# Four graph layers on one core: node tables made earlier, a strip loaded first, layer 3's last step in chunks of four blocks

## The chip, the cores and the metric

The kernel runs on one core of a Trainium2 chip. The metric is the device time of one execution in microseconds; three runs of the kernel before took 11522.8, 11523.45 and 11529.24 us, median 11523.45 us.

The engines are TensorE (PE, matrix products; its weight loads are listed apart as PEld), VectorE (DVE), ScalarE (ACT), GpSimd (POOL) and SyncE (SP). SP issues most of the DMAs; POOL issues the indirect ones, which gather or scatter one row per partition. SBUF is the on-chip memory with 128 partitions, PSUM the one into which PE writes. The engines run side by side and are held in order by semaphores only.

## The reference

A graph of 6250 nodes with 48 features each and 206250 directed edges goes through four layers. After each one the result is added to the features and normalized over the 48 features (mean and variance):

```python
x = _layernorm(x + L0(x))   # Chebyshev polynomials of the graph, 16 terms
x = _layernorm(x + L1(x))   # messages gated by a small network over 40 edge features
x = _layernorm(x + L2(x))   # messages by relation (8 relations), two products each
x = _layernorm(x + L3(x))   # normalized neighbour sum, one 48x48 product, relu
```

Layer 0 needs, for each of 15 steps, the product of the scaled adjacency matrix with a table of 6250x48. Layer 1 needs for each edge, beside its features, data of both its nodes: `h[dst]`, `node_mult[dst]` and embeddings of the node types. The gate gets the term

```python
ei = emb[atom_z[src]]; ej = emb[atom_z[dst]]
adapt_logit = jnp.sum(ei * (ej @ adaptW.T), axis=-1, keepdims=True)
```

Layer 3 ends with `out = relu(h @ W.T + b)`, where `h` is the sum over the neighbours, normalized by both degrees.

## The kernel before

The nodes are padded to 49 blocks of 128 (`NB = 49`, `P = 128`); a table of node features is a tile of 128 partitions by 49 blocks by 48 features, 2352 elements per partition. The kernel is a row of stages. Each one (`stage`) ends with clearing its semaphores and a barrier of all engines, so that no instruction of a stage overlaps one of the next. The order in time is:

- `sort_edges` sorts the edges by their nodes and scatters records into device memory.
- `pair_tables` works out which pairs of edge tile and block of nodes meet (a chain of short DVE operations with five products of PE in between), stores these tables and loads them again in the form in which the engines read them. Beside it PE and ACT compute `x @ weights[k]` for all 16 terms of layer 0: for each of 49 blocks a transpose (L660) and two products (L670), which ACT copies out; a store of seven blocks follows each seventh block. PE waits for all 16 loads of `w_y` (L811), which SP issues first.
- `build_counts` builds the adjacency matrix as counts, once in f32 and once as narrow strips in fp8, one strip of 128 x 6272 bytes (784 KB) for each of 49 blocks.
- `layer0` runs the 15 passes. A pass multiplies the 49 strips with the table, split in three bf16 parts (L1183). SP loads strips into seven buffers `cbuf` (L1136), and for each group of seven strips the rows `xw_b` of the next term (L1141). Its list begins with `term` (L1171) and `b0` (L1173), then reads `many` and branches (the other branch is for multigraphs and is not taken here), and then comes the first group: `load_xw` waits for DVE to release the buffer (`s_xw_free`), and the seven strips are queued behind it. DVE at the same time waits for `term`, scales it and splits it (L1258 to L1262); PE may start when that is done and strip 0 has landed.
- A second stage of `layer0`, "out0", normalizes the result and builds what layer 1 gathers from: `u_table`, 6272 rows of 81 floats (48 of the features times `mult`, then `mult`, then 32 of the embedding times `adaptW`). For that SP loads `emb`, `embT`, `adapt`, `kind` and `mult`; PE multiplies; DVE copies the result into `emb` (L1387); ACT stores the whole as `z_table`; POOL gathers one row for each node, 49 indirect DMAs (L1367); DVE copies the second half into `u_rows` (L1398) and splits the first half into three bf16 parts `e_parts` (L1403, L1405). SP stores `u_rows` (L1359) when all three pieces are there, and waits for the landing.
- `layer1_edges`, `end_of_layer1`, `table_of_layer2`, `layer2_edges` and `end_of_layer2` follow. `table_of_layer2` works in chunks of four blocks: four transposes (L1923), four products with 512 columns (L1928), sixteen of 96x96 (L1936).
- `layer3` loads the strips once more, sums the neighbours, normalizes, and in its last step goes block by block: DVE copies the block of `agg` to `hc` (L2204), PE transposes it (L2185), ACT copies the transpose to `hT` (L2194), PE multiplies it with `wt` (L2187), DVE adds the bias (L2206). Two buffers of each exist, but the order on DVE is copy, wait for the product, add, then the next copy. The normalization and the store of the output follow.

Of the kernel before, what the change touches and what calls it, by code (L numbers as in the profile page):

```python
# [15 lines left out]
P = 128  # L16
N = 6250
D = 48
# [87 lines left out]
def gnn_kernel(nc, h, out):  # L106
# [14 lines left out]
    with ctx:  # L121
# [19 lines left out]

        edges2 = lane[:, :, 1:2].rearrange("p t o -> p (t o)"), r_row, weight, place2, sorted2

        with ExitStack() as c1:
# [7 lines left out]
            doff = sb("doff", [P, KB * P], F32, c1)  # L152
            pair_tables(nc, h, sb, (cnt, start1, ends, lower, ones), block_of, eye, tabs, doff, dram, x_sb, xw, passed)
            build_counts(nc, sb, tabs, doff, sorted1, counts, strips8, outdeg, many, edges2, passed)

        with ExitStack() as c6:
            e_parts = sb("e_parts", [P, NB, 3 * EM], BF16, c6)
            layer0(nc, h, sb, strips8, strip32, many, xw, x_sb, outdeg, eye, passed, edges2, z_table, u_table, e_parts)
# [436 lines left out]
def pair_tables(nc, h, sb, tables, block_of, eye, tabs, doff, dram, x_sb, xw, passed):  # L595
# [12 lines left out]
    with stage(nc, "pairs") as (sem, c1):  # L608
# [9 lines left out]
        under = tab("under_p", KB * P)  # L618
        tile_no = tab("tile_no_p", NT)
# [5 lines left out]
        picked = sb("picked_p", [P, KB, JB], F32, c1)  # L625
# [7 lines left out]
        CB, HK = 7, K // 2  # L633
        w_y = sb("w_y", [D, K, D], F32, c1)
# [8 lines left out]
        with nc.Block() as block:  # L643
            @block.gpsimd
            def _(pool):
# [4 lines left out]
                count(tile_no[:, :], [[1, NT]], 0)  # L650
                count(pair_no[:, :], [[1, KB * P]], 0)
                count(k_col[:, :], [[P, KB]], 1)
                count(col_no[:, :], [[1, JB]], 0)

            @block.tensor
            def _(pe):
# [17 lines left out]
                def ended_before(n):  # L674
# [3 lines left out]
                    mm.then_inc(s_mat, 1)  # L678
                pe.wait_ge(s_tab, 1)
# [47 lines left out]
            def _(dve):  # L727
                step = in_order(dve, s_chain)
                dve.wait_ge(s_iota, 5)
                v = nc.vector  # L730
                step(v.memset(quad[:, :, :], 0.0))
# [15 lines left out]
                for n in range(2):  # L747
                    step(v.tensor_scalar(ended[n][:, :], tile_no[:, :], ends[:, n:n + 1], None, ALU.is_ge))
# [9 lines left out]
                step(v.tensor_scalar(under[:, :], pair_no[:, :], re[:, :], None, ALU.is_lt))  # L758
                step(v.scalar_tensor_tensor(row_of[:, :], pair_no[:, :], rs[:, :], under[:, :], ALU.is_ge, ALU.mult))
# [23 lines left out]
                step(v.tensor_tensor(picked[:, :, :], got[:, :, JB:2 * JB], cmp[:, :, :], ALU.mult))  # L783
                step(v.tensor_reduce(shift[:, :], picked[:, :, :], AX.X, ALU.add))
# [299 lines left out]
def layer0(nc, h, sb, strips8, strip32, many, xw, x_sb, outdeg, eye, passed, edges2, z_table, u_table, e_parts):  # L1084
# [9 lines left out]
    with stage(nc, "cheb") as (sem, c4):  # L1094
# [30 lines left out]
        with nc.Block() as block:  # L1125
            @block.sync
            def _(sp):
# [16 lines left out]

                def group(k, rr, p, first):
                    load_xw(k, rr, p)
                    for u in range(U):
                        load((k - 1) * NB, rr, u, first)

                def wide_group(k, rr, p, first):  # L1150
                    load_xw(k, rr, p)
                    n = ((k - 1) * NGR + rr) * U
                    if first:
                        load_wide(0, 0, True)
# [16 lines left out]
                sp.dma_start(term[:, 0, :, :].rearrange("p b o -> p (b o)"),  # L1171
                             xw[0:1, :, :, :].rearrange("k p b o -> p (k b o)")).then_inc(s_last, 16)
                sp.dma_start(b0[:, :], h["b0"]).then_inc(s_b0, 16)  # L1173
# [1161 lines left out]
```

## Time and profile before

| what | us |
|---|---|
| median of the runs | 11523.45 |
| profiled execution | 11519.9 |
| its span, first to last instruction | 11518.1 |
| PE busy | 8430.3 (73%) |
| POOL busy | 6861.9 (60%) |
| DVE busy | 5654.7 (49%) |
| ACT busy | 2455.6 (21%) |

The profile is of one execution. Busy time is the time in which an engine worked on an instruction; waiting, branching and the issuing of DMAs are not in it. An f32 matrix product is listed as two records of PE and two of PEld. The span leaves out what lies before the first and behind the last instruction, 1.8 us here. In the views below, L1183 is line 1183 of the kernel, a queue such as SPq is the engine's list of DMA issues, and "[2.84 <-PE acc L2086]" behind an instruction says how long its engine had been idle before it and what ended that. A granted clock of 1.00 is 2.4 GHz, one of 0.50 is 1.2 GHz.

### The profile page before, as it was taken

The numbers are of one execution on the slowest core, as the hardware profiler recorded it, in microseconds if no ns is written. First come the engines' busy times: TensorE is split into PE (matmuls) and PEld (weight loads), VectorE is DVE, ScalarE is ACT, GpSimd is POOL, SyncE is SP. The second block draws the span as 40 slices with busy tenths as digits, with TensorE's granted clock in tenths as the row PEclk, the third lists the DMA queues.
The fourth block names the chain that finished last, engine by engine and source line by source line (L and its number), as shares of the span: only waits on it lengthen the run. The fifth ranks groups of instructions, "written<-read, shape, count | busy, mean of one in ns | idle before, by whom it ended". The sixth has DMA issues, their size and how long they took to land. (4 is left out here: it accounts for less than half of the span.)

```text
span 11518.1 us, 243360 instructions
## 1 busy us (share of the span) xinstructions
PE 8430.3 (73%) x66830; PEld 6947.6 (60%) x66831; DVE 5654.7 (49%) x21570; ACT 2455.6 (21%) x7474; POOL 6861.9 (60%) x7283
## 2 busy tenths in 40 slices
PE   5888888875555559999999879999997533333336
PEld 4666666631111129999999868888885433333336
DVE  8444444427787862222222256666665233443342
ACT  1333333324444420000000022222221000000000
POOL 2777777712222237777776467777773377777750
PEclk9999999996666669999999955555555555555557
DMA  4111111124444348888888622222222111111123
GB/s 166 32 32 32 32 32 32 32 91 149 145 150 150 122 141 271 269 268 265 266 267 267 210 52 51 51 51 51 51 51 36 34 21 21 21 21 21 21 44 113
DMA packets 839154, 1189.23 MB, mean 103 GB/s; under 512 B 448557, under 2 KB 664510, under 8 KB 831886
## 3 DMA queue, kind: packets, MB, share of 16 engines
q1 hardware_dynamic: 289330, 786.78, 21.6%
q0 software_dynamic: 211744, 150.26, 7.4%
q10 hardware_dynamic: 337854, 249.12, 7.2%
q8 instruction: 149, 2.44, 0.1%
q14 instruction: 77, 0.63, 0.0%
HBM read 878.67 MB, written 306.90 MB: 103 GB/s over the span
## 5 line engine op out<-in xcount | busy, mean ns | idle before, releaser
L1183 PE MATMUL acc<-parts,cbuf 128*128 128x144 bf16 x36015 | 2263.7, 227 | 60.9 <-DMA cbuf<-strips 37.3
L1183 PEld LDWEIGHTS acc<-parts,cbuf 128*128 128x128 fp8e4 x36015 | 2262.6, 98 | 62.0 <-issue 62.0
L300 POOL DMA_INDIRECT sorted<-record_s,row_s x1616 | 1638.1, 1014 | 704.6 <-issue 701.9
L2251 POOL DMA_INDIRECT sorted<-record2c,row2c x1616 | 1571.2, 972 | 667.3 <-issue 524.3
L1410 POOL DMA_INDIRECT got<-r_table,ring x1668 | 1586.9, 951 | 511.9 <-issue 474.3
L1410 POOL DMA_INDIRECT got<-u_table,ring x1668 | 1581.4, 948 | 514.7 <-issue 390.0
L1786 PE MATMUL sum<-got,onehot 128*128 128x48 f32 x3336 | 800.8, 415 | 1316.7 <-issue 964.9
L1786 PEld LDWEIGHTS sum<-got,onehot 128*128 128x128 f32 x3336 | 742.8, 328 | 1374.7 <-issue 1009.0
L915 PE MATMUL acc_b<-at_dst,at_src 128*128 128x512 bf16 x2272 | 903.6, 558 | 774.7 <-DVE at_dst L1019 358.5
L992 POOL CAST narrow_b<-wide_b 128x512 fp8e4<-128x512 f32 (+1 forms) x637 | 416.2, 655 | 1266.8 <-ACT wide_b L949 1264.6
L915 PEld LDWEIGHTS acc_b<-at_dst,at_src 128*128 128x128 bf16 x2272 | 281.7, 124 | 1397.0 <-issue 1367.9
L1019 DVE TENSOR_SCALAR at_dst<-lanes_b,doff,ends_b 128x512 bf16<-128x512 f16 x2272 | 973.0, 428 | 0.0
L1300 DVE TENSOR_REDUCE y<-acc 128x192 f32<-128x576 f32 x210 | 133.6, 678 | 1628.0 <-PE acc L1183 1628.0
L1018 DVE TENSOR_SCALAR at_src<-lanes_b,ends_b 128x128 bf16<-128x128 f16 x2272 | 678.1, 298 | 355.0 <-issue 225.3
L407 PE MATMUL found<-nxt_s,hotT_s 49*128 49x98 f32 x3232 | 816.4, 431 | 0.0
L1819 DVE TENSOR_TENSOR agg<-agg,sum 128x48 f32 x1668 | 339.8, 204 | 912.6 <-PE sum L1786 733.7
L1582 PEld LDWEIGHTS sum_p<-msg,onehot 128*128 128x128 f32 x3336 | 719.1, 316 | 8.4 <-DVE msg L1678 3.6
L407 PEld LDWEIGHTS found<-nxt_s,hotT_s 49*128 49x128 f32 x3232 | 717.2, 324 | 5.9
L1582 PE MATMUL sum_p<-msg,onehot 128*128 128x49 f32 x3336 | 705.9, 383 | 1.6
L519 DVE TENSOR_TENSOR prod_s<-found,hot_s 128x392 f32<-128x392 f32 x404 | 228.8, 566 | 710.8 <-PE found L407 710.8
L949 ACT ACTIVATE wide_b<-acc_b 128x512 f32<-128x512 f32 (+1 forms) x637 | 363.4, 571 | 989.9 <-PE acc_b L915 674.6
L381 PE MATMUL turned_s<-eye_b_s,hot_s 128*98 128x128 bf16 x1620 | 268.8, 320 | 393.5 <-DVE hot_s L460 393.5
(319 smaller groups left out, 12735.4 us busy)
## 6 DMA issues: line engine op xcount, KB each, us to landing
cbuf<-strips SPq DMA_DIRECT2D x784, 784.0 KB
counts<-wide_b ACTq DMA_DIRECT2D x98, 768.0 KB, 3.3
counts<-wide_b ACTq DMA_DIRECT2D x49, 1024.0 KB
strips<-narrow_b ACTq DMA_DIRECT2D x12, 3136.0 KB, 14.3
sorted<-fill_s SPq DMA_DIRECT2D x53, 688.0 KB
rec_b<-sorted SPq DMA_DIRECT2D x106, 344.0 KB
rec<-sorted SPq DMA_DIRECT2D x421, 86.0 KB
record_s<-in_attr ACTq DMA_DIRECT2D x404, 80.0 KB
```

The costliest lines, as they stand in the source:

```text
L300: pool.indirect_dma_start(out=sorted1, out_offset=bass.IndirectOffsetOnAxis(ap=row[:, u, j:j + 1].bitcast(U32), axis=0), in_=record[:, u, ...
L407: mm = nc.tensor.matmul(found[v][:, j * BK:(j + 1) * BK], hotT32[:, v, j * P:(j + 1) * P], nxt[:, u, j, :], start=True, stop=True)
L915: mm = nc.tensor.matmul(acc[:, bass.ds(at[v % 2 * CHUNK + u], BANK)], at_src[:, v, u, :], at_dst[:, v, u, :], start=False, stop=True, skip ...
L949: nc.scalar.activation(wide[:, b * BANK:b * BANK + w], bank(b), ACT.Copy, accum_out=part[:, bass.ds(s, 1), b:b + 1].rearrange("p o b -> p ...
L992: nc.gpsimd.tensor_copy(narrow[:, half, 4 * b:4 * b + n, r * P:(r + 1) * P], wide[:, b * BANK:b * BANK + n * P].rearrange("p (j c) -> p j ...
L1018: nc.vector.tensor_scalar(at_src[:, v, u, :], lanes[:, 0:P], of[:, 1:2], None, ALU.is_equal)
L1019: mark = nc.vector.tensor_scalar(at_dst[:, v, u, :], lanes[:, :], doff[:, bass.ds(c * CHUNK + u, 1)], of[:, 0:1], ALU.add, ALU.is_equal)
L1183: mm = nc.tensor.matmul(of_strip(p, u, 0, W3), cbuf[:, u, s * P:(s + 1) * P], parts[:, slot, s, :], start=(s == 0), stop=(s == NB - 1))
L1410: pool.indirect_dma_start(out=got[:, slot, j, :], out_offset=None, in_=table, in_offset=bass.IndirectOffsetOnAxis(ap=ring[:, ring_slot, j: ...
L1582: mm = nc.tensor.matmul(sum_p[:, j * MW:(j + 1) * MW], onehot[:, u, j, :], msg[:, u % 2, j, :], start=True, stop=True)
L1786: mm = nc.tensor.matmul(sum_p[u % 2][:, j * D:(j + 1) * D], onehot[:, u, j, :], got[:, u, j, :], start=True, stop=True)
L2251: pool.indirect_dma_start(out=self.out, out_offset=bass.IndirectOffsetOnAxis(ap=self.row[:, b, t:t + 1].bitcast(U32), axis=0), in_=self.re ...
```

## The change

Three parts.

1. What "out0" made of the embeddings moves into `pair_tables`: its loads go ahead of those of `w_y` on SP, the product ahead of the others on PE, the copy into `emb` ahead of the table chain on DVE, the store of `z_table` behind `w_y` on SP, the gathers behind the iotas on POOL, and the copies and the three parts behind the table chain on DVE. `e_parts` lives through the whole kernel. `u_table` is written in two DMAs: columns 48 to 80 from `u_rest` at the end of SP's list in `pair_tables`, columns 0 to 47 in "out0". To make room, `tile_no`, `under` and `picked` share other tiles, and `doff` has 2272 columns instead of 4096, with the broadcast that loads it cut alike.
2. In `layer0` SP reads `many` first, then loads strip 0, `term`, `b0`, the six other strips, and `xw_b` last.
3. Layer 3's last step runs over 12 chunks of four blocks and one of one, written out without a loop. PE transposes straight out of `agg`, so `hc` and its copies go.

```diff
@@ pair_tables: gpsimd
-                count(tile_no[:, :], [[1, NT]], 0)
                 count(pair_no[:, :], [[1, KB * P]], 0)
...
+                pool.wait_ge(s_ztab, 16)
+                pool.wait_ge(s_kind, 32)
+                for b in range(NB):
+                    pool.indirect_dma_start(out=of_node[:, b, :], out_offset=None, in_=z_table,
+                                            in_offset=bass.IndirectOffsetOnAxis(ap=kind[:, b:b + 1].bitcast(U32), axis=0)
+                                            ).then_inc(s_node, 16)
@@ pair_tables: tensor
+                pe.wait_ge(s_small, 48)
+                nc.tensor.matmul(ps[0:Z, 0:EM], embT[:, :], adapt[:, :], start=True, stop=True).then_inc(s_adapted, 1)
                 pe.wait_ge(s_tab, 1)
@@ pair_tables: vector
-                dve.wait_ge(s_iota, 5)
                 v = nc.vector
+                dve.wait_ge(s_adapted, 1)
+                v.tensor_copy(emb[:, EM:2 * EM], ps[0:Z, 0:EM]).then_inc(s_emb, 1)
+                dve.wait_ge(s_iota, 4)
...
+                dve.wait_ge(s_kind, 32)
+                dve.wait_ge(s_node, 16 * NB)
+                step(v.tensor_copy(u_rest[:, :, 0:1].rearrange("p b o -> p (b o)"), mult[:, :]))
+                step(v.tensor_copy(u_rest[:, :, 1:1 + EM], of_node[:, :, EM:2 * EM]))
+                dve.sem_inc(s_rest, 1)
+                rest = of_node[:, :, 0:EM]
+                for n in range(3):
+                    part = e_parts[:, :, n * EM:(n + 1) * EM]
+                    step(v.tensor_copy(part, rest))
+                    if n < 2:
+                        step(v.tensor_tensor(rest, rest, part, ALU.subtract))
@@ pair_tables: sync
+                sp.dma_start(emb[:, 0:EM], h["emb"]).then_inc(s_small, 16)
+                sp.dma_start(embT[:, :], h["embT"]).then_inc(s_small, 16)
+                sp.dma_start(adapt[:, :], h["adaptT"]).then_inc(s_small, 16)
+                sp.dma_start(kind[:, :], h["kind"]).then_inc(s_kind, 16)
+                sp.dma_start(mult[:, :], h["mult"]).then_inc(s_kind, 16)
                 for j in range(K):
...
+                sp.wait_ge(s_emb, 1)
+                sp.wait_ge(s_small, 48)
+                sp.dma_start(z_table, emb[:, :]).then_inc(s_ztab, 16)
                 sp.wait_ge(s_tab, 6)
...
-                sp.dma_start(doff[:, :], t_off.to_broadcast([P, KB * P])).then_inc(s_loaded, 16)
+                sp.dma_start(doff[:, :], t_off[:, 0:NCH * CHUNK].to_broadcast([P, NCH * CHUNK])).then_inc(s_loaded, 16)
                 sp.wait_ge(s_loaded, 64)
+                sp.wait_ge(s_rest, 1)
+                sp.dma_start(u_table.rearrange("(b p) f -> p b f", p=P)[:, :, D:UW], u_rest[:, :, :]).then_inc(s_rest, 16)
+                sp.wait_ge(s_rest, 17)
@@ layer0: sync
                 def group(k, rr, p, first):
-                    load_xw(k, rr, p)
+                    if not first:
+                        load_xw(k, rr, p)
                     for u in range(U):
                         load((k - 1) * NB, rr, u, first)
+                        if first and u == 0:
+                            rest_of_first()
+                    if first:
+                        load_xw(k, rr, p)
@@ layer0, stage out0: sync, vector (the rest of what the pair tables now do goes)
+                sp.dma_start(mult[:, :], h["mult"]).then_inc(s_mult, 16)
+                sp.wait_ge(s_rows6, 1)
+                sp.dma_start(u_table.rearrange("(b p) f -> p b f", p=P)[:, :, 0:D], u_rows[:, :, :]).then_inc(s_tab6, 16)
                 sp.wait_ge(s_tab6, 16)
...
-                dve.wait_ge(s_adapted, 1)
-                nc.vector.tensor_copy(emb[:, EM:2 * EM], adapted[0:Z, 0:EM]).then_inc(s_emb, 1)
...
+                dve.wait_ge(s_mult, 16)
+                nc.vector.tensor_tensor(u_rows[:, :, :], x_sb[:, :, :], wide_ap(mult[:, :]), ALU.mult).then_inc(s_rows6, 1)
@@ layer3: tensor
+                def turn(c):
+                    b, n = quads[c]
+                    if c > 1:
+                        pe.wait_ge(s_hT, c - 1)
+                    for j in range(n):
+                        tr = nc.tensor.transpose(acc[c % 2][0:D, j * P:(j + 1) * P], agg[:, b + j, :], eye[:, :])
+                    tr.then_inc(s_tn, 1)
+
+                def times_w(c):
+                    b, n = quads[c]
+                    pe.wait_ge(s_hT, c + 1)
+                    if c > 1:
+                        pe.wait_ge(s_o, c - 1)
+                    for j in range(n):
+                        mm = nc.tensor.matmul(acc[2 + c % 2][:, j * D:(j + 1) * D], hT[:, c % 2, j * P:(j + 1) * P], wt[:, :],
+                                              start=True, stop=True)
+                    mm.then_inc(s_mm, 1)
+                turn(0)
+                for c in range(len(quads)):
+                    if c + 1 < len(quads):
+                        turn(c + 1)
+                    times_w(c)
@@ layer3: scalar, vector
+                for c, (b, n) in enumerate(quads):
+                    act.wait_ge(s_tn, c + 1)
+                    if c > 1:
+                        act.wait_ge(s_mm, c - 1)
+                    nc.scalar.activation(hT[:, c % 2, 0:n * P], acc[c % 2][0:D, 0:n * P], ACT.Copy).then_inc(s_hT, 1)
...
+                for c, (b, n) in enumerate(quads):
+                    dve.wait_ge(s_mm, c + 1)
+                    nc.vector.tensor_tensor(v[:, b:b + n, :], acc[2 + c % 2][:, 0:n * D].rearrange("p (b o) -> p b o", o=D),
+                                            b3[:, :].unsqueeze(1).to_broadcast([P, n, D]), ALU.add).then_inc(s_o, 1)
```

## Rows read from the trace of the kernel before

**Rows 1.** Busy time by stretch: us, each engine's busy us (instructions), granted clock, DMA share, GB/s.
```profile
core 0: us, PE busy (x) PEld busy (x) DVE busy (x) ACT busy (x) POOL busy (x), PEclk, DMA share, GB/s
2359.00:2559.80 200.80, 181.80 (x328) 79.44 (x328) 23.79 (x56) 56.68 (x147) 5.34 (x5) 1.00 0.31 108
...
4255.30:6583.10 2327.80, 2263.70 (x36015) 2262.59 (x36015) 581.48 (x1065) 207.41 (x1618) 1571.24 (x1616) 0.99 0.83 264
6583.10:6677.00 93.90, 0.60 (x2) 0.47 (x2) 24.17 (x17) 0.24 (x1) 52.62 (x49) 0.50 0.30 40
6677.00:8795.00 2118.00, 2043.23 (x10042) 1840.42 (x10042) 1447.56 (x6692) 607.25 (x1261) 1581.61 (x1669) 0.54 0.24 50
...
8840.90:9035.00 194.10, 169.51 (x477) 101.64 (x478) 28.94 (x65) 32.75 (x48) 0.00 (x0) 0.50 0.12 42
...
11388.10:11494.50 106.40, 50.82 (x147) 29.99 (x147) 17.47 (x98) 13.24 (x49) 0.00 (x0) 0.50 0.00 0
```

**Rows 2.** Groups by line in layer 3's last step: busy, mean ns, idle before.
```profile
L2187 PE MATMUL acc<-wt,hT 48*128 48x48 f32 x98 | 32.2, 427 | 17.6 <-ACT hT L2194 17.6
...
L2185 PE MATMUL acc<-eye,hc 128*48 128x128 f32 x49 | 18.6, 380 | 51.4 <-DVE hc L2204 51.4
```

**Rows 3.** Timeline, layer 3's last step: start us, us, instruction, idle before.
```profile
11390.46 0.19 DVE L2204 COPY hc<-agg 128x48 f32 x1 [2.85 <-DMA b<-in_l_b]
...
11494.53 2.61 DVE L2211 SCALAR_TENSOR_TENSOR x_sb<-v,x_sb 128x2352 f32<-128x2352 f32 x1
```

**Rows 4.** Timeline, table stage of layer 2.
```profile
8853.66 1.05 PE L1923 MATMUL turned<-eye,xc 128*48 128x128 f32 x4
8853.76 0.68 ACT L1959 ACTIVATE hT<-hp,b 96x512 f32<-96x512 f32 x1 [1.02 <-PE hp L1928]
...
8862.63 7.14 PE L1936 MATMUL rp<-w,hT 96*128 96x96 f32 x32
```

**Rows 5.** Timeline, the stage behind layer 0.
```profile
6583.14 0.37 SPq L1352 DMA_DIRECT2D emb<-in_emb  x1
...
6586.28 2.60 DVE L1073 TENSOR_REDUCE col<-x_sb 128x49 f32<-128x2352 f32 x1
...
6600.77 2.61 DVE L1395 TENSOR_TENSOR u_rows<-x_sb,mult 128x2352 f32<-128x2352 f32 x1
...
6654.42 0.94 POOL L1367 DMA_INDIRECT of_node<-z_table,kind  x1 [0.30 <-issue]
...
6657.82 0.39 SPq L1359 DMA_DIRECT2D u_table<-u_rows  x1
...
6676.98 0.26 SPq L1486 DMA_DIRECT2D w<-in_l_w  x1
```

**Rows 6.** DMA issues: count, KB each, median us from issue to landing.
```profile
u_table<-u_rows SPq DMA_DIRECT2D x1, 1984.5 KB, 18.3
...
strips<-narrow_b ACTq DMA_DIRECT2D x12, 3136.0 KB, 14.3
```

**Rows 7.** Timeline, start of the pair tables.
```profile
2358.99 7.33 SPq L811 DMA_DIRECT2D w_y<-in_w  x16
...
2367.62 0.62 PE L660 MATMUL turned_y<-eye,x_sb 128*48 128x128 f32 x2
```

**Rows 8.** Timeline, start of layer 0, and of layer 3 (last two rows).
```profile
4255.32 0.34 SPq L1171 DMA_DIRECT2D term<-xw  x1
...
4260.53 2.61 DVE L1258 TENSOR_TENSOR scaled<-term,dis 128x2352 f32<-128x2352 f32 x1 [2.84 <-DMA term<-xw]
...
4271.09 2.61 DVE L1262 TENSOR_TENSOR parts<-scaled,parts 128x2352 bf16<-128x2352 f32 x1
...
4278.59 4.13 SPq L1136 DMA_DIRECT2D cbuf<-strips  x7
...
4283.74 0.52 PE L1183 MATMUL acc<-parts,cbuf 128*128 128x144 bf16 x3 [37.35 <-DMA cbuf<-strips]
...
11198.13 0.19 DVE L2121 TENSOR_SCALAR ci<-outdeg 128x49 f32<-128x49 f32 x1 [0.94 <-PEq L96]
...
11198.97 24.98 SPq L2066 DMA_DIRECT2D cbuf<-strips  x9
```

More of the change, by code:

```diff
@@ L151, in gnn_kernel @@
             tabs = sb("tabs", [P, PE_ROW * KB * P // LOADS], I16, c1)
-            doff = sb("doff", [P, KB * P], F32, c1)
-            pair_tables(nc, h, sb, (cnt, start1, ends, lower, ones), block_of, eye, tabs, doff, dram, x_sb, xw, passed)
+            doff = sb("doff", [P, NCH * CHUNK], F32, c1)
+            pair_tables(nc, h, sb, (cnt, start1, ends, lower, ones), block_of, eye, tabs, doff, dram, x_sb, xw, (z_table, u_table, e_parts), passed)
             build_counts(nc, sb, tabs, doff, sorted1, counts, strips8, outdeg, many, edges2, passed)
         with ExitStack() as c6:
-            e_parts = sb("e_parts", [P, NB, 3 * EM], BF16, c6)
-            layer0(nc, h, sb, strips8, strip32, many, xw, x_sb, outdeg, eye, passed, edges2, z_table, u_table, e_parts)
+            layer0(nc, h, sb, strips8, strip32, many, xw, x_sb, outdeg, eye, passed, edges2, u_table)
             with ExitStack() as c78:
@@ L592, with pair_tables @@
 I16 = mybir.dt.uint16
-def pair_tables(nc, h, sb, tables, block_of, eye, tabs, doff, dram, x_sb, xw, passed):
+def pair_tables(nc, h, sb, tables, block_of, eye, tabs, doff, dram, x_sb, xw, node_tables, passed):
     cnt, start1, ends, lower, ones = tables
@@ L633, in pair_tables @@
         CB, HK = 7, K // 2
+        z_table, u_table, e_parts = node_tables
+        emb = sb("emb", [Z, 2 * EM], F32, c1)
+        embT = sb("embT", [EM, Z], F32, c1)
+        adapt = sb("adapt", [EM, EM], F32, c1)
+        kind = sb("kind", [P, NB], I32, c1)
+        mult = sb("mult_p", [P, NB], F32, c1)
+        of_node = sb("of_node", [P, NB, 2 * EM], F32, c1)
+        u_rest = sb("u_rest", [P, NB, 1 + EM], F32, c1)
+        s_small, s_adapted, s_emb, s_ztab, s_node, s_rest, s_kind = (
+            sem("s_small"), sem("s_adapted"), sem("s_emb"), sem("s_ztab"), sem("s_node"), sem("s_rest"), sem("s_kind"))
         w_y = sb("w_y", [D, K, D], F32, c1)
@@ L747, in _ @@
                 for n in range(2):
-                    step(v.tensor_scalar(ended[n][:, :], tile_no[:, :], ends[:, n:n + 1], None, ALU.is_ge))
+                    step(v.tensor_scalar(ended[n][:, :], tile_no, ends[:, n:n + 1], None, ALU.is_ge))
                 dve.wait_ge(s_mat, 1)
@@ L782, in _ @@
                 step(v.tensor_tensor(cmp[:, :, :], col_no[:, :].unsqueeze(1).to_broadcast([P, KB, JB]), wide(jj), ALU.is_equal))
-                step(v.tensor_tensor(picked[:, :, :], got[:, :, JB:2 * JB], cmp[:, :, :], ALU.mult))
-                step(v.tensor_reduce(shift[:, :], picked[:, :, :], AX.X, ALU.add))
+                step(v.tensor_tensor(cmp[:, :, :], got[:, :, JB:2 * JB], cmp[:, :, :], ALU.mult))
+                step(v.tensor_reduce(shift[:, :], cmp[:, :, :], AX.X, ALU.add))
                 step(v.tensor_tensor(packed[:, 0, :], shift[:, :], k_col[:, :], ALU.add))
@@ L2163, in layer3 @@
         col = sb("col11", [P, 2, NB], F32, c11)
-        s_w, s_hc, s_tn, s_hT, s_mm, s_o = (
-            sem("s_w11"), sem("s_hc11"), sem("s_tn11"), sem("s_hT11"), sem("s_mm11"), sem("s_o11"))
+        s_w, s_tn, s_hT, s_mm, s_o = (
+            sem("s_w11"), sem("s_tn11"), sem("s_hT11"), sem("s_mm11"), sem("s_o11"))
         s_chainb, s_rtb, s_rtib = sem("s_chain11b"), sem("s_rt11b"), sem("s_rti11b")
-        def blocks(eng, body):
-            with eng.Fori(0, NB // 2) as i:
-                for u in range(2):
-                    body(i * 2 + u, u)
-            body(NB - 1, 0)
+        quads = [(b, min(4, NB - b)) for b in range(0, NB, 4)]
         with nc.Block() as block:
```

85 lines of the change are left out of this document (14 added, 71 removed).

## The prediction

> **What bounds the kernel now.** I read the page first. Its busy shares name no single bound: PE 73%, POOL 60%, DVE 49% of 11518.1 us, and its fourth part, the chain that ended last, names only the tail. So I cut the span at the stage borders and read one row per stage [rows 1]. Each stage ends in a barrier of all engines, so a microsecond saved or lost on a stage's own longest chain arrives whole at the end, unless a later stage gives it back. Three rows matter. Layer 0 (4255.3 to 6583.1) is bound by PE, 2263.70 us busy of 2327.8, so what counts there is when PE may start. The stage behind it (6583.1 to 6677) has PE at 0.60 us and DVE at 24.17 us of 93.9, POOL 52.62 us: it waits. The last step of layer 3 (11388.1 to 11494.5) has PE at 50.82 us of 106.4 and every other engine lower: a chain of short instructions handed from engine to engine. The stage into which work is moved, the pair tables (2359 to 2559.8), has PE at 181.80 of 200.8 us and POOL at 5.34 us.
>
> Then I read the groups by line and the timelines of those stretches. In the last step PE is idle 51.4 us before the 49 transposes, released by DVE's copy of `hc`, and 17.6 us before the products, released by ACT [rows 2]: nothing overlaps. The profiled execution took 11519.9 us, 1.8 us more than its span; the median of the runs, 11523.45 us, is 3.55 us above it. The sum is made against 11519.9 and then carried over.
>
> **Layer 3's last step in chunks of four.** Before, the first copy starts at 11390.46 and the operation behind the last block at 11494.53 [rows 3]: 104.1 us for 49 blocks, 2.12 us each. After, there are 12 chunks of four and one of one; PE transposes chunk c+1 before it multiplies chunk c, and the copies to `hc` go. The nearest rows are the table stage of layer 2, also in chunks of four, f32, at a granted clock of 0.50, as the last step has now [rows 1, 4]. Four transposes of 128x48 take 1.05 us. Products with a stationary 96x128 tile go at 7.14 us for 32 records, two records to a product, so 0.446 us each; here the stationary tile has the same 128 columns and the moving one 48 instead of 96 columns, and I take the same 0.446. A chunk is then 1.05 + 4 x 0.446 = 2.83 us of PE. ACT's copy of 512 columns (0.68 us) and the addition on DVE lie beside it: the copy of chunk c runs while PE multiplies chunk c-1 (1.78 us). So 12 x 2.83 + 0.71 for the single block = 34.7 us, and some 0.5 us for the last result and its addition. Both versions wait for the weights first. 11390.5 + 34.7 + 0.5 = 11425.7 instead of 11494.53: 68.8 us less. Ends: if transposes follow each other at 0.22 us, the row's 1.05 us less one whole transpose of 0.38 [rows 2] over the three steps between, a chunk is 2.66 us, 70.9 less in all. If nothing of a chunk overlapped, 1.05 + 0.68 + 1.78 + three hand-overs of 0.1 = 3.8 us, 46.6 in all, 57 less.
>
> The clock is the other question here. The granted clock of the table stage is 0.50, the level of 1.2 GHz, though PE is busy 169.51 of 194.1 us in it, and layer 0's bf16 products run at 0.99 (2.4 GHz) [rows 1]. The Trainium skill ("TensorE: Matmul & The Clock Gate", Part 1, "What's actually happening") says that the default is the throttled state and that sustained activity releases it. By that rule PE, gapless after the change, would be released, and the sum would be that of rival A below. I forecast the level that the same kind of work had in the table stage.
>
> **The node tables, taken out of the stage behind layer 0.** Before, that stage runs from 6583.14 to 6676.98 [rows 5], 93.8 us. DVE starts the normalization only at 6586.28, behind the product of the embeddings; it and the rows times `mult` end at 6600.77 + 2.61 = 6603.38; the 49 gathers on POOL reach 6654.42 + 0.94; the copy follows, and the store is issued at 6657.82, lands 18.3 us later [rows 6], and the next stage starts 0.86 us after that. After, DVE starts with the stage, 14.5 us of normalization and 2.6 us of product, so the store is issued at about 17.3 us. It writes 6272 pieces of 192 B where there were 6272 of 324 B. By bytes it lands in 10.8 us, by pieces in 18.3; the store of 3136 KB in as many pieces of 512 B took 14.3 [rows 6], so neither rule holds alone. I take 15. Stage: 17.3 + 15 + 0.9 = 33.2 us, 60.6 less (57.3 to 64.8).
>
> **The same work beside the pair tables.** Everything that the moved part issues: three small loads for the product and two for `kind` and `mult` on SP ahead of the 16 loads of `w_y`; one product on PE; one copy on DVE ahead of the pair tables; the store of `z_table` on SP; 49 gathers on POOL; seven DVE operations, one more DMA of 6272 pieces of 132 B at the end of SP's list, and a DVE wait for the gathers. PE's first transposes start at 2367.62, 1.3 us after SP has issued the last `w_y` [rows 7], so PE waits for those loads. An issue is 7.33/16 = 0.46 us; five ahead make PE 2.3 us late, and as PE is busy from there nearly to the end, the stage is 2.3 us longer (0 if the loads were not what it waited for). DVE's wait for the product: in the old stage DVE was past it 3.1 us after the stage's start [rows 5]; here PE, the stage's bound, starts 8.6 us after it and now 2.3 us later still, and I count nothing. The gathers last to 6655.4, 72 us after the old stage's start [rows 5]; here the store of `z_table` comes behind `w_y`, some 7 to 9 us later, so they end near 2440, and the DVE operations that need them stand behind the whole table chain. The copies and parts are some 8 us of DVE, the 132 B store at most 18.3 us. All lies beside PE's 181.80 us; without that cover it would cost those 26 us. The shorter broadcast into `doff` is hidden too. The operations of `tile_no` and `picked` that go were hidden.
>
> **The first strip ahead.** Before, SP issues `term` at 4255.32; DVE starts on it at 4260.53; the five operations end at 4271.09 + 2.61 = 4273.70, when PE may start. But the strips are queued behind a load of `xw_b` that waits for DVE until 4278.2, so they are issued at 4278.59 and PE starts at 4283.74 [rows 8], 10.0 us after its operands. After, strip 0 is issued first, then `term`, `b0`, the other six, and `xw_b` last. That takes the 10 us away; what is late next is `term`: the branch on `many` is now ahead of it (in layer 3 the same read puts the first load 0.84 us behind DVE's first operation [rows 8]; 0.9) and 784 KB are in front of it. Layer 0's 264 GB/s at a share of 0.83 [rows 1] are 318 GB/s, 2.5 us for a strip. DVE starts 3.4 us later, PE at 4277.1: 6.6 us less. Ends: 8.5 less if only the read and one issue (0.6) count; 8.4 more if `term` came behind all seven strips (18.4 us late).
>
> **Sum.** -68.8 - 60.6 + 2.3 - 6.6 = -133.7; 11519.9 - 133.7 = 11386.2, and against the median 11389.8 us.
>
> **Rivals.** (A) The clock rises in layer 3's last step: from its first instruction on that would halve PE's 34.7 us, 17.3 less, 11372.5; rising after a part of it, between that and the forecast. For it: PE has no gap now; against it: the table stage stayed at 0.50 over whole chunks. 0.2. (B) The chunks don't overlap, 3.8 us each: 11402. The order of PE's work speaks against it, and ACT's 0.68 us fits into 1.78. 0.07. (C) `term` lands behind the strips: 15 us more than forecast, 11405. It is issued before six of them. 0.07. (D) The change doesn't do what it says in the stage behind layer 0: the store keeps 18.3 us, as its pieces are as many, and the 132 B store is late too: 3 to 10 us more, 11396. 0.06. (E) Slower than before: layer 0's passes keep the lower clock. They have 0.99 now [rows 1]; each microsecond at 0.50 costs half of itself, so 267 us of the 2327.8 at 1.2 GHz eat the gain and a whole stage there would give about 12500 us. Nothing in the change touches the passes but PE's start, which comes with more strips loaded. 0.02. Layer 1 is the other place with little slack, PE 2043.23 of 2118 us at 0.54 [rows 1], but its share of work per gather is unchanged.
>
> **How the numbers follow.** Forecast 0.58, its own range 11382 to 11398; the rivals 0.42 in all. The range runs from A with a fast store (11368, and 2 us for what the other stages do from run to run) to C with a slow one: 11366 to 11408. Every case but E is far below 11523, so faster by over 0.2% (23 us, about what a measurement of this kernel can tell from no change) 0.97, within 0.01, slower 0.02.
>
> **What would show it.** The stage behind layer 0 about 33 us long with POOL at 0, the landing of its store between 11 and 18 us; PE's first layer 0 product 22 us behind the stage's first load instead of 28.4; the pair stage 203 us with 49 gathers inside; the last step's 49 blocks in 35 us with PE busy nearly throughout at 0.50. A clock of 1.00 there shows A, gaps of 0.7 us before each chunk's products B. If the stages are as said and the time isn't, some stage that nobody touched has moved, and the forecast is wrong for that reason.

## The result, and the profile after

The changed kernel takes 11353.01 us (median of 4 runs, 11346.73 to 11356.55); the kernel before, beside it, 11523.48 us (11522.8 to 11529.24, 4 runs). The ratio is 0.9852, 95% interval 0.9839 to 0.9866: 170.5 us less. The forecast was 11389.8 us, 133.7 less, with a range of 11366 to 11408. The sign was right and the size was not: 13 us more went than the range allowed.

Busy time by stretch of the changed kernel, to be set against [rows 1]; columns as there. The span is 11345.0 us (before 11518.1).

```profile
2359.00:2562.00 203.00, 182.45 (x330) 79.91 (x330) 32.04 (x64) 56.68 (x147) 55.07 (x53) 1.00 0.45 115
2562.00:4214.30 1652.30, 898.67 (x2282) 281.68 (x2282) 1329.63 (x4657) 704.73 (x1912) 418.74 (x640) 0.66 0.40 142
4214.30:6539.30 2325.00, 2266.81 (x36015) 2265.70 (x36015) 581.87 (x1065) 207.34 (x1618) 1568.88 (x1616) 0.99 0.83 264
6539.30:6575.30 36.00, 0.00 (x0) 0.00 (x0) 16.48 (x9) 0.24 (x1) 0.00 (x0) 0.50 0.53 34
6575.30:8695.10 2119.80, 2064.71 (x10042) 1869.62 (x10042) 1449.71 (x6692) 607.32 (x1260) 1582.82 (x1669) 0.53 0.24 50
8695.10:11284.40 2589.30, 1145.11 (x6282) 1017.61 (x6282) 983.15 (x3993) 36.71 (x58) 1585.87 (x1669) 0.53 0.18 36
11284.40:11345.00 60.60, 34.87 (x147) 27.81 (x147) 20.98 (x22) 7.59 (x14) 0.00 (x0) 0.50 0.05 21
```

The second row is the surprise. It is `build_counts`, no instruction of which the diff changes, and no row of it stands ahead of the prediction because I had no step there. Before, in the same view:

```profile
2559.80:4255.30 1695.50, 907.38 (x2282) 282.89 (x2282) 1322.51 (x4657) 704.49 (x1911) 417.34 (x640) 0.66 0.40 138
```

The same instructions, the same granted clock of 0.66, and 43 us less. No engine's busy time moved by more than 9 us, and PE's and VectorE's in opposite directions; the DMA engines ran at 142 against 138 GB/s, and that is because the same bytes move in less time. The differences by stage, from borders read to a hundredth (negative is faster after):

```
stage                     before    after    difference   forecast
pair tables                200.8    203.0        +2.2        +2.3
build_counts              1695.6   1652.3       -43.3         0
layer 0                   2327.7   2325.0        -2.7        -6.6
behind layer 0              93.9     36.0       -57.9       -60.6
layer 1's edges           2118.0   2119.8        +1.8         0
up to the last step       2593.1   2589.3        -3.8         0
last step, to the store    124.6     55.5       -69.1       -68.8
sum                                            -172.8      -133.7
```

The last step of layer 3 in the changed kernel, its timeline (start us, us, instruction, idle before), to be set against [rows 2] and [rows 3]:

```profile
11290.36 1.05 PE L2189 MATMUL acc<-eye,agg 128*48 128x128 f32 x4
11290.55 0.36 DVE L2223 TENSOR_TENSOR v<-acc,b 128x192 f32<-128x192 f32 x1 [6.94 <-PE acc L2198]
...
11291.34 1.94 PE L2198 MATMUL acc<-wt,hT 48*128 48x48 f32 x8
11291.45 0.59 ACT L2213 ACTIVATE hT<-acc 48x512 f32<-48x512 f32 x1 [2.26 <-PE acc L2189]
...
11293.21 1.05 PE L2189 MATMUL acc<-eye,agg 128*48 128x128 f32 x4
```

From one group of four transposes to the next are 2.85 us, where 2.83 were forecast; ScalarE's copy lies wholly inside PE's products.

The stage behind layer 0 and the start of layer 0, against [rows 5] and [rows 8]:

```profile
4215.60 0.35 SPq L1176 DMA_DIRECT2D cbuf<-strips  x1
...
4215.99 0.43 SPq L1186 DMA_DIRECT2D term<-xw  x1
...
4222.90 2.61 DVE L1306 TENSOR_TENSOR scaled<-term,dis 128x2352 f32<-128x2352 f32 x1 [6.28 <-DMA term<-xw]
...
6553.84 2.61 DVE L1410 TENSOR_TENSOR u_rows<-x_sb,mult 128x2352 f32<-128x2352 f32 x1
6556.47 0.39 SPq L1393 DMA_DIRECT2D u_table<-u_rows  x1
6575.28 0.31 SPq L1491 DMA_DIRECT2D w<-in_l_w  x1
```

The store of the node rows is issued 17.2 us into its stage, as forecast, and the next stage begins 18.8 us after the issue: less 0.9 us of barrier, 18 us of landing, not 15.

### The profile page after: what moved, and what is told of

The parts are those of the page before. It is cut to its first block and busy times, and to the rows that moved or that the text cites. A ratio compares the mean times of both kernels' runs of the same rounds, so it can differ in the third digit from the quotient of the medians.

```text
span 11345.0 us, 242830 instructions
## 1 busy us (share of the span) xinstructions
PE 8428.8 (74%) x66830; PEld 6975.0 (61%) x66831; DVE 5652.9 (50%) x21485; ACT 2450.2 (22%) x7438; POOL 6858.0 (60%) x7282
## 6 DMA issues: line engine op xcount, KB each, us to landing
strips<-narrow_b ACTq DMA_DIRECT2D x12, 3136.0 KB, 13.1
```

## The experiments

**Where the 43 us come from: layout or work?** The change does two things to the SBUF in which `build_counts` lives. `e_parts` is now allocated for the whole kernel and takes 9408 B of each partition, and `doff` is 7296 B shorter: the stage's tiles start 2112 B later, which is 64 B more than a multiple of 256. `wide` and `narrow`, the sources of the stage's stores, started 192 B past a multiple of 256 before and start on one after. Theory L says that this is the cause; the rival, that it is the timing with which the new pair tables hand over. Four kernels tell them apart.

e1, the kernel before with the two allocations alone:

```diff
+        e_parts = sb("e_parts", [P, NB, 3 * EM], BF16)
...
-            doff = sb("doff", [P, KB * P], F32, c1)
+            doff = sb("doff", [P, NCH * CHUNK], F32, c1)
```

> The kernel before with only the SBUF layout of the change: e_parts allocated for the whole kernel and doff cut to 2272 columns with its broadcast; no work is moved. The stage that builds the counts was 42.8 us shorter after the change (1695.5 to 1652.7), though no line of it was edited. Theory L (layout): its tiles begin 2112 bytes higher, so that the sources of its stores, wide and narrow, start at a multiple of 256 bytes instead of 192 beyond one. Expected then: the build stage 40 to 45 us shorter, the last strip store landing in about 7.2 us instead of 9.9, the total 11475 to 11486. Rival T (timing): the stage is shorter because of when it starts or what the moved work leaves behind: total 11518 to 11530, stage 1690 to 1700.

Measured: 11485.11 us against 11526.13 beside it, ratio 0.9965 (0.9953 to 0.9978), 41 us less; its `build_counts` is 1655.2 us.

e2, the kernel before with the other two parts of the change, the first strip and the chunks of layer 3.

> The kernel before with the strip loaded first and layer 3's last step in chunks, and nothing in the pair tables. Theory L: layout of the build stage as before, so it stays at 1695 us; layer 3's last step 68 to 70 us shorter, layer 0 some 3 to 6 us shorter; total 11448 to 11455. Rival T or any cause in the code of later stages: build stage shorter than 1690 us, total below 11440.

Measured: 11452.46 us, ratio 0.9938 (0.9921 to 0.9954), 73.7 us less; `build_counts` 1689.9 us, the last step 55.5 us, PE's first product 22.4 us into layer 0.

e3, the kernel before with 64 B of nothing:

```diff
+        pad_w = sb("pad_w", [P, 16], F32, c2)
         wide = sb("wide_b", [P, JB * BANK], F32, c2)
```

> The kernel before with one unused tile of 64 bytes per partition ahead of wide in the build stage: wide, narrow and the tiles behind move up by 64 bytes, to a multiple of 256; lanes, at_src, at_dst and doff, which the compute engines read, stay. Theory L in its DMA form (the store's source start counts): build stage about 1653 us, total 11478 to 11486, last strip store about 7.2 us. Rival L2 (the engines' own tiles at_src, at_dst, doff count, or the smaller doff): stage and total as before, 11523. Rival T: as before.

Measured: 11492.14 us, ratio 0.9971 (0.996 to 0.9983), 34 us less; `build_counts` 1650.7 us. It has nothing else of the change, not even the shorter `doff`, and has the gain.

e4, the changed kernel with a tile of 192 B ahead of `rec`, which puts the sources back where they were.

> The kernel after the change with one unused tile of 192 bytes per partition ahead of the build stage's first tile: all of that stage's large tiles start 192 bytes beyond a multiple of 256 again, as in the kernel before. Theory L: the stage goes back to about 1695 us and the total to 11391 to 11399, near the forecast of 11389.8; last strip store about 9.9 us. Rival T: no change, 11347 to 11357.

Measured: 11384.77 us, ratio 0.9879 (0.9863 to 0.9896), 31.8 us more than the changed kernel and 5 us from the forecast; `build_counts` 1687.0 us. Every one of the four moves the way L says, and the rival falls: e1 and e3 move none of the work and have the gain, and e4 loses it with all the work moved. The sizes are less exact. e3 is 6 us slower than L's range and e4 6 us faster; e2's time is in L's range, though its `build_counts` is 5.7 us shorter than before, just under the 1690 us that was set for the rival.

**Which store?** The stage stores rows of counts out of `wide` (pieces of 4608 to 8192 B) and, every four rows, byte strips out of `narrow` (6272 pieces of 512 B; the last strip store has 128 B pieces). In e5 only `narrow` is off a multiple of 256, in e6 only `wide`:

```diff
 e5
+        pad_n = sb("pad_n", [P, 48], F32, c2)
         narrow = sb("narrow_b", [P, 2, NB, ROWS * P], FP8, c2)
 e6
+        pad_w = sb("pad_w", [P, 48], F32, c2)
         wide = sb("wide_b", [P, JB * BANK], F32, c2)
+        pad_n = sb("pad_n", [P, 16], F32, c2)
         narrow = sb("narrow_b", [P, 2, NB, ROWS * P], FP8, c2)
```

> The changed kernel with an unused tile of 192 B per partition ahead of `narrow` alone: the byte strips start at 192 bytes past a multiple of 256, as in the kernel before, the count rows (`wide`) stay at a multiple of 256. Both sources off together cost 31.8 us against the changed kernel (11384.77 against 11353.01). Theory N, it is the strip stores (pieces of 128 B; the last of them took 9.9 us to land where it was off and 7.2 us where it was on): 11378 to 11388, the engines' register loads behind a strip store take about 11.7 us at the ninth decile again instead of 9.8. Rival W, it is the count rows' store (pieces of 6144 B, 239 against 234 ns a packet): 11348 to 11360. Both in equal shares: near 11369.

> The changed kernel with 192 B of unused tile ahead of `wide` and 64 B ahead of `narrow`: the count rows' source is off a multiple of 256, the byte strips' source is on one. The mirror of e5. Theory N: 11348 to 11360. Rival W: 11378 to 11388. Whatever they are, what e5 and e6 add to 11353 should sum to about 32 us if the two effects are separate.

Measured: e5 11385.99 us (0.9882, 0.9866 to 0.9899), e6 11356.4 us (0.9853, 0.9837 to 0.987). It is the strips, 33 us. The count rows give 3 us, hardly more than two kernels that differ in nothing would. The DMA issues show it directly. Before, around the stage's end (count, KB, median us from issue to landing):

```profile
strips<-narrow_b ACTq DMA_DIRECT2D x1, 784.0 KB, 9.9
counts<-wide_b ACTq DMA_DIRECT2D x1, 576.0 KB, 3.1
```

The changed kernel, the same two, and its twelve large strip stores (against 14.3 us in [rows 6]):

```profile
strips<-narrow_b ACTq DMA_DIRECT2D x1, 784.0 KB, 7.2
counts<-wide_b ACTq DMA_DIRECT2D x1, 576.0 KB, 3.1
...
strips<-narrow_b ACTq DMA_DIRECT2D x12, 3136.0 KB, 13.1
```

And e5's, off again:

```profile
strips<-narrow_b ACTq DMA_DIRECT2D x12, 3136.0 KB, 14.1
```

The Trainium skill ("DMA: Bandwidth & Descriptors", "How a descriptor splits into AXI transactions") says that a descriptor is cut into transactions that must begin at multiples of 256 B, and that one starting off them reads bytes it doesn't use. The trace agrees in direction: the 128 B pieces took 9.9 against 7.2 us, the 512 B pieces 14.3 against 13.1, and the count rows shown, in pieces of 4608 B, 3.1 in both. It is so in every kernel here: the store of 128 B pieces takes 9.9 us in the four whose strips start 192 B off (before, e2, e4, e5) and 7.2 or 7.3 in those whose strips start on a multiple, wherever its landing is listed; the large ones take 14.1 to 14.4 us off and 12.1 to 13.6 on, where ScalarE issues them. The small tiles behind `narrow` moved with it in e3 and e5; that they matter isn't excluded by a run, but ScalarE, which writes the first of them, was busy for 704.5 us before and 704.7 after.

**How a microsecond or two of a store become 30 of the stage.** ScalarE, VectorE and PE all read table values into registers from SBUF in this stage, and the records of these loads show that one which comes within the 10 us behind a strip store can last until the store is nearly through. ScalarE has 49 of them and 12 come behind a strip store: 11.7 us at the ninth decile before (nine in ten are shorter), 9.8 after, and some 3.7 for the ordinary ones. Sums over the stage, us, from the trace's records of register loads:

```
            ScalarE (49)   VectorE (284)   PE (284)   build_counts
before          261            735            881        1695.6
after           235            693            855        1652.3
e5 strips off   262            719            882        1682.4
e6 counts off   236            707            862        1665.0
e7              176            695            857        1657.1
e9              205            729            878        1713.5
e10             236            635 (142)      871        1636.4
e11             210            715            867        1673.6
```

From after to e5 each of the three grows by 26 to 27 us, the stage by 30. Over the twelve kernels that leave the loads of VectorE and PE as they are and store each strip once (before, after, e1 to e8, e11, e12), the stage follows VectorE's column nearly one for one, 1.06 us of stage for each us of loads, from 691 us in a stage of 1650.7 (e3) to 735 in 1695.6 (before). That holds too for e6 and e12 (707 and 706 us, 1665.0 and 1664.5), which have their strips on a multiple like the changed kernel. Only a part of it is the stall behind a strip store: of the 26 us from after to e5, ScalarE has all and PE 21 to 23 in loads within 10 to 12 us of such a store, VectorE only 8 to 11; the rest of VectorE's growth is spread over its other loads, and why those last longer no run here shows.

Whose growth is it that counts? e7 moves ScalarE's load ahead of the strip store:

```diff
                     at = values(nc, mybir.EngineType.Activation, tabs[64:65, ...], NCH + HOTS)
+                    if r == 0 and (not isinstance(s, int) or s > 0):
+                        save_strips(i, s - ROWS, 1 - half, ROWS)
...
-                    if r == ROWS - 1:
-                        save_strips(i, s - (ROWS - 1), half, ROWS)
```

> The changed kernel, with ScalarE's register load of the next row of count tiles issued ahead of the strip store of the four rows before (the store moves behind the load, at the head of the next row; nothing else). Theory S, ScalarE's stall behind a strip store is on the path of build_counts: its twelve register loads that follow a strip store take 9.8 us each at the ninth decile, and ordinary ones about 2 to 5 us, so up to 12 x 5 to 12 x 8 us = 60 to 95 us go, if the activation that follows the store isn't held too: 11260 to 11300. Rival Q, the store holds ScalarE's own queue whatever comes next (the instruction behind the store waits just as long): 11350 to 11358. Rival P, the stall goes but PE and DVE take the time back, as they have 8 PSUM banks of slack: 11310 to 11345.

Measured: 11356.95 us (0.9856, 0.9839 to 0.9872), no gain. The time is the one that rival Q gave, but not for Q's reason: ScalarE's stall did go, 59 us of it, and behind each of the twelve stores its next copy starts 0.7 to 0.9 us after the issue. What the trace shows is P, the other engines taking the time back, and all of it, where P had left 8 to 43 us of gain. Waits in `build_counts` (engine, line, waited for: us in total, times, longest us), the changed kernel:

```profile
DVE at_src L1058 <- issue: 227.0, 176, 7.6
DVE at_src L1058 <- PE acc_b L955: 78.7, 58, 3.5
...
PE acc_b L955 <- DVE at_dst L1059: 319.5, 190, 7.5
PE acc_b L955 <- ACT acc_b L978: 231.7, 104, 12.6
```

and e7:

```profile
PE acc_b L955 <- DVE at_dst L1059: 355.7, 181, 7.7
PE acc_b L955 <- ACT acc_b L978: 196.4, 101, 6.9
```

PE waits 35 us less for ScalarE and 36 us more for VectorE. A reading that fits is that the three are held at the same moment, and freeing one leaves it waiting for another.

e9 makes each strip store twice (a second `act.dma_start` of the same tile to a table that nothing reads).

> The changed kernel with every strip store of build_counts made twice, the second time to a table that nothing reads. Theory L (every register load of PE, DVE and ScalarE that comes behind a strip store waits until it is through; DVE sets the stage's pace, so what a strip store gets longer, the stage gets longer): the second store lengthens each of the twelve stalls by about 9.8 us, 118 us; with the slope of e5 (30 us of build_counts for 12 x 1.9 us of stall, 1.3) up to 150: 11453 to 11505. Rival, the stores only take up DMA bandwidth that is free (build_counts is paced elsewhere, and the difference of 30 us is of the layout in some other way): 11353 to 11380.

Measured: 11411.73 us (0.9903, 0.9886 to 0.9919), 58.7 us more, 61 in the stage, 5.1 us a store: outside both ranges. The stage does pay for strip stores, so the rival falls, but it pays about half of what L had. ScalarE's issue of the second store is itself held, for 9.70 us in the first of them, and ScalarE's register loads got 31 us shorter in sum; that part of the second burst replaces the stall of a register load and doesn't add to it.

e10 reads VectorE's tile numbers 16 at a time:

```diff
-                        if v % 2 == 0:
-                            tile = values(nc, mybir.EngineType.DVE, tabs[32:33, bass.ds(c * CHUNK, LOADS)], NT - 1)
+                        if v == 0:
+                            tile = values(nc, mybir.EngineType.DVE, tabs[32:33, bass.ds(c * CHUNK, 2 * LOADS)], NT - 1)
```

> The changed kernel with VectorE's tile numbers in build_counts loaded into registers 16 at a time (every fourth chunk) and not 8 at a time; nothing else. Theory L: DVE's register loads (about 285 loads, 693 us in sum, of which 227 us show as idle time of DVE ahead of `at_src`) are on the path, so half of them gone is worth a part of 227/2 = 113 us: 11240 to 11320. Rival P, PE or ScalarE's own loads pace the stage and DVE's are hidden: 11348 to 11358.

Measured: 11336.44 us (0.984, 0.9824 to 0.9857), 16.6 us less than the changed kernel, between the two expectations. Its waits:

```profile
DVE at_src L1058 <- PE acc_b L955: 153.5, 81, 5.1
DVE at_src L1058 <- issue: 150.0, 64, 9.5
```

Of VectorE's idle time behind its own loads 77 us went and 75 us came back as waiting for PE. An undisturbed load of 16 values takes 3.58 us, one of 8 takes 1.83: the price is by the value, so half as many loads saved only 57 us in the sum.

e11 lets GpSimd issue the twelve strip stores (`pool.dma_start` behind its last cast of four rows).

> The changed kernel with the first twelve strip stores issued by GpSimd, which makes the casts that they store, and not by ScalarE (the last, of one row, stays). Theory L, the stall of the register loads is the burst on the DMA engines and not ScalarE's queue: DVE's and PE's loads near a store still take up to 8 to 10 us, the build stage doesn't gain: 11340 to 11420, GpSimd's writing of 6272 descriptors a store comes on top as far as its casts are late for it. Rival, it is ScalarE's queue that holds the others: the stage loses its twelve stalls, 11260 to 11330.

Measured: 11369.66 us (0.9867, 0.985 to 0.9883), 16.7 us more. VectorE's and PE's longest register loads are still 8.0 and 10.4 us (8.4 and 9.8 in the changed kernel), so it is not ScalarE's queue that holds them. L's range was 11340 to 11420.

**The other two terms.** e8 issues `term` and `b0` ahead of the read of `many` and all strips behind them.

> The changed kernel with the loads of `term` and `b0` issued ahead of the read of `many`, then the seven strips, then `xw_b`: `term` no longer lies behind the first strip's load, which is what the first pass waits for (strip issued, term landed about 6.9 us after its issue, PE at 22.2 us of the stage). Theory: PE starts at about 18 to 20 us of the stage instead of 22.2, 2 to 4 us are gained: 11349 to 11351, hardly more than a run differs. Rival: term's 6272 pieces ahead of the strip delay the strip as before the change, PE starts at 22 to 28 us: 11353 to 11359.

Measured: 11354.56 us (0.9854, 0.9838 to 0.987). PE's first product is 19.3 us into the stage, 2.9 earlier than 22.2, as the theory had it; the whole time, which lies in the rival's range, can't show so little.

e12 gives the node table rows of 384 B and not 324:

```diff
-UW = D + 1 + EM
+UW = 96
```

(with `u_rest` widened, its 15 new columns set to zero).

> The changed kernel with rows of 384 B in the node table (15 floats of zeros behind the 81), so that the 6272 pieces of 192 B that out0 stores start at multiples of 128 B and not of 4 B. Theory R, the store goes by its pieces alone (18.3 us to land for 324 B each before, about 18 us for 192 B each after): out0 stays at 36 to 37.5 us, 11350 to 11362 with what the wider rows cost the gathers of layer 1. Rival, pieces off a boundary are what costs: the landing falls towards the 10 to 14 us of the strip stores (6272 pieces of 512 B, aligned), out0 at 28 to 33 us, 11345 to 11350.

Measured: 11346.83 us (0.9848, 0.9831 to 0.9864). The time moved by 6 us only, as its `build_counts` was 1664.5 us in the profile, but the stage behind layer 0 is 26.1 us, in e13 to e15 too (35.9 to 37.8 in the changed kernel and e4 to e11). The gathers of the wider rows cost nothing that shows: layer 1's edges take 2118.8 us, and 2119.8 in the changed kernel. Its timeline:

```profile
6567.82 2.61 DVE L1411 TENSOR_TENSOR u_rows<-x_sb,mult 128x2352 f32<-128x2352 f32 x1
6570.45 0.39 SPq L1394 DMA_DIRECT2D u_table<-u_rows  x1
6579.35 0.32 SPq L1492 DMA_DIRECT2D w<-in_l_w  x1
```

8.9 us from the issue to the next stage instead of 18.8, with the same 6272 pieces of 192 B out of the same tile. Only the row pitch in DRAM changed, from 324 B to 384 B, and with it where each piece begins, from multiples of 4 B to multiples of 128 B; no run parts the two. Theory R, that the store goes by its number of pieces, falls. The rival, a landing of 10 to 14 us, has the direction, and the store was faster still.

**Together.** e13 is the changed kernel with e8, e10 and e12; e14 adds e7's order; e15 also reads PE's bank numbers 26 at a time, every fourth chunk.

> The changed kernel with the edits of e8, e10 and e12 together: `term` first, 16 tile numbers in one register load of VectorE, rows of 384 B in the node table. If their gains add up as the stages showed them (16 us in build_counts, 3 us at PE's start in layer 0, 11 us in out0): 11323. Rival, what the build stage gains is within the spread of that stage between profiles (1649.5 to 1664.5 us in kernels whose tiles of the stage lie alike) and e12's gain is partly used up there: 11330 to 11345.

> e13 with ScalarE's register load ahead of the strip store as in e7. In e7 PE waited 35 us less for ScalarE and 36 us more for VectorE, and the time stood still. Theory L (the three engines stall at once behind a strip store, and taking one out leaves the others): with VectorE's loads halved there is less of that left, 5 to 20 us below e13. Rival, PE's own loads hold it: within 4 us of e13.

> e14 with PE's bank numbers read 26 at a time (every fourth chunk) and not 10 at a time. If the register loads of all three engines together are what stands behind each strip store, this is the one that frees the path: PE idles 190 us ahead of its matmuls after its own loads, half of it could go, 20 to 60 us below e14. Rival, longer single loads (VectorE's of 16 took 3.59 us against 1.83 us of 8 undisturbed) leave nothing: within 4 us of e14, or above.

Measured: e13 11324.28 us (11316.58 to 11329.09, 5 runs; 0.9826, 0.9813 to 0.9839), 201 us below the kernel before beside it (11525.32) and 28.7 below the changed one, where the stages added up to 11323. e14 11328.54 us (0.9832, 0.9818 to 0.9845): 4 us above e13 and not 5 to 20 below, so nothing more was to be had from ScalarE, although VectorE's loads are fewer. e15 11638.04 us (1.0099, 1.0084 to 1.0115), slower than the kernel before: on the side of its rival, which had "or above", but 310 us above e14. Its waits in `build_counts`, now 1954.4 us:

```profile
PE acc_b L956 <- issue: 808.3, 129, 13.9
PE acc_b L956 <- ACT acc_b L979: 77.3, 24, 8.0
...
DVE at_src L1059 <- PE acc_b L956: 520.4, 124, 11.7
```

A load of 26 values took PE 7.4 us in the median, where two of 10 values had taken 2.4 each, and it stands ahead of every sixteen products; PE's idle time behind its own loads is now 808 us. I had counted loads, and it is the values and what lies beside them that cost.

## Why the prediction missed, point by point

- **Layer 3's last step**: right. -68.8 forecast, -69.1 measured; chunk period 2.83 against 2.85 us; PE at 0.50 throughout. The step ran its 34.87 us of PE without a rise, as the table stage's row [rows 1] had said. By the rule told from the Trainium skill ("TensorE: Matmul & The Clock Gate", Part 1, "What's actually happening") the clock would have risen and rival A held; the trace doesn't agree with it here.
- **The stage behind layer 0**: the end of VectorE's work was right (17.3, measured 17.2 us); the store was mis-sized. I took 15 us between 10.8 (by bytes) and 18.3 (by pieces); it was 18, 3 us more. That looks like "by pieces", and e12 shows that it isn't: with as many pieces of as many bytes, another row pitch in DRAM, and with it other first bytes of the pieces, gave 8 us. Half of rival D happened; the 132 B store of the pair tables was hidden, as that stage's +2.2 us shows.
- **Pair tables**: right, +2.2 for +2.3. PE's first transpose starts 2.1 us later, at 2369.75, and had waited for `w_y`; the 49 gathers and the store of the other columns lie beside PE's work.
- **The first strip ahead**: PE starts 6.1 us earlier, for 6.6 forecast; `term` lands 6.9 us after its issue, behind the first strip, and e8 gets 2.9 of that back. The passes themselves were 3.4 us longer in this profile; over the kernels here they vary between 2287 and 2296 us, so the layer shows only 2.7.
- **The step that failed**: "The shorter broadcast into `doff` is hidden too", and with it every allocation, costed at nothing. I asked what the broadcast's time was hidden behind, and not what moving a tile's end does to all tiles behind it. A shift of 2112 B put the sources of the strip stores on a multiple of 256 B and was worth 43.3 us in the profile, 41 us by e1 and 34 by e3 in the times: the largest missing term by far. The forecast's own last sentence of what would show it wrong, a stage that nobody touched has moved, is what happened.
- One sum of the rivals doesn't come out, and the forecast didn't rest on it: under E, layer 0's work at half the clock would cost its whole 2328 us again and give about 13700 us, not 12500.
- Forecast and ledger: -133.7 - 43.3 (layout) + 2.7 (store) + 3.9 (layer 0) - 2.0 (the two stretches in between, within what they vary) - 0.4 (the rest) = -172.8.

That the start address of the strips' source is the cause is shown (e3 and e5, each one tile of nothing). That it acts through the register loads of three engines at once is supported by their equal growth of 26 us and by e7's exchange of 35 against 36, but not shown: most of VectorE's growth, the one that the stage follows, is not behind a strip store, e9's second store cost 5.1 us of stage for some 10 us of transfer, e5's lengthening of 1 to 2 us cost 2.5, and no run here separates those two prices. `build_counts` also varies from 1649.5 to 1664.5 us between kernels with both sources aligned and the same work in it, and VectorE's loads with it, so a single profile of that stage is good to some 10 us; and the seven runs of e3 lie between 11477 and 11499 us, so its 34 us and e1's 41 don't differ clearly.

## What to carry to other kernels

An allocation that grows, shrinks or moves is an edit to every stage whose tiles lie behind it: work out the shift, and look at whether a DMA source crosses onto or off a multiple of 256 B, above all where pieces are of a few hundred bytes. Look likewise at the row pitch of a DRAM table that is stored in short pieces (e12). Where several engines stall together, taking one's stall away can be worth little: ScalarE's 59 us were worth nothing here, VectorE's 57 were worth 17. And a merged register load costs by its values, so look at what the engine could do beside it first.

## What the runs showed of the hardware that I had not expected

- 6272 pieces of 192 B stored at a DRAM pitch of 324 B took 18 us to land; at 384 B, 8 us (e12 to e15).
- 6272 pieces of 128 B out of SBUF took 9.9 us from 192 B past a multiple of 256, 7.2 us from a multiple; of 512 B, 14.3 and 13.1 us.
- A register load behind a 3136 KB store of such pieces waits up to 12 us on ScalarE, which issues the store, and up to 8 and 10 us on VectorE and PE, which have nothing to do with its queue; those two wait as long when GpSimd issues it (e11).
- The length of a stage of 1650 to 1695 us followed the sum of VectorE's register loads, 691 to 735 us, nearly one for one over twelve kernels.
- Register loads cost by the value: VectorE 1.83 us for 8 and 3.58 for 16, PE 2.4 for 10 and 7.4 in the median for 26.
